# The transposed squares of a query half move into a score bank, and in five heads a projection unit moves ahead of the third scores

## The chip, the cores and the metric

The kernel runs on one core of one Trainium2 chip. The metric is the device time of one execution in microseconds; the median of three runs of the kernel before is 1301.42 us (1301.31 to 1301.54). TensorE is called PE here, VectorE DVE, ScalarE ACT, GpSimd POOL and SyncE SP. Each engine works through its own list of instructions in order and waits for the others by semaphores only.

## The reference, cut to what matters

Input is x with 1024 rows of 512 numbers, all in fp32. Attention has 32 query heads and 8 key/value heads of width 128, with a root-mean-square norm of q and k, a linear position bias per head and a causal mask. A feed-forward net of width 1792 with 4-bit weights and group scales runs on the same normalised rows, and the two results are combined.

```
xn = layernorm(x)
q, k, v = xn @ Wq.T, xn @ Wk.T, xn @ Wv.T            # 32, 8, 8 heads of 128
q, k = rmsnorm(q, q_norm_w), rmsnorm(k, k_norm_w)
scores = q @ k.T / sqrt(128) + slope[h] * (j - i)     # masked where j > i
s = (softmax(scores) @ v).reshape(1024, 4096) @ Wo.T
g = silu(down(silu(gate(xn)) * up(xn)))
out = x + s * g
```

## The kernel before, in words

Products keep fp32 accuracy by splitting each operand in a high and a low part (names ending in `_h` and `_l`) and adding three matmuls. ACT copies the high part out of a PSUM bank, DVE subtracts it from the bank and so makes the low part.

After a start (layer norm, first keys and queries) the feed-forward net runs until about 262 us. Then come the heads, 0 to 31, in eight groups of four; heads of one group share a key and a value. Head h is place j = h % 4 of group g = h // 4. Group 0 is called "first", group 7 "last", the six between "steady". Each engine's list of a head is written out by hand in a function `group(g, kind)`, one for PE (L1307 on), DVE (L941 on), ACT and POOL, and no scheduler changes it.

In a head, query rows come in eight tiles of 128, taken from tile 7 down to 0; idx 0 to 7 counts them in that order. For each tile PE makes scores (`scores`, L1118) into one of two score areas S[0] and S[1], each two banks wide, alternating by idx. DVE adds the bias and negates (`logits`, L829), ACT takes the exponential (`exp`, L575), DVE multiplies by the inverse sum (`normalise`, L843), PE transposes the result in one or two lots of up to four 128x128 blocks into one of two banks T[0] and T[1] (`lot`, L1101), and ACT (L565) and DVE (L820) write the high and low parts of a lot. PE then multiplies by the values (`values`, into a bank O). A half is 512 query rows: half 1 holds tiles 7 to 4, half 0 tiles 3 to 0. The query projection of a half (`qc0_j` and `qc1_j`), the values of a half (`v0_j` of the head before, `v1_j` of this head) and the output projection units (`w0_j` to `w3_j`, six matmuls each) take turns on the two banks O[0] and O[1].

The norm of q needs sums of squares along partitions. ACT squares a half of q into `sq`; PE transposes those four blocks (`squares`, L1162), DVE sums them (`mean_sq`, L862) and POOL makes inverse roots of them. Half 0 of this head is done inside `values` of v0_j, after nine of its twelve matmuls; half 1 of the next head is done late in this head.

Transposed parts are numbered in the order in which PE makes them (`PARTS`, `part_no`). PE waits at each part with `pe.wait_ge(tr_lo, no - 1)` (L1105, L1171): the part two before it must have been read by DVE for the last time. In the kernel before, the squares of half 0 are such a part in bank T[0], so the second lot of tile 7, in the same bank, waits until DVE has summed them. The same wait makes the first lot of tile 5 wait for the subtraction of tile 6's first lot, which is two parts before it.

A projection unit waits for its bank (the output two before it must be read) and for the outputs that it multiplies: `w0_j` with even j reads the half that `v0_j` of this same head has just given, so it waits for DVE's subtraction there (`v_lo`, L857); with odd j it doesn't.

The engines' lists of the heads, in short, from PE's (L1333 on):

```
q_proj(qc0_j) with lots(h-1, 0) and scores(h, 1) inside; values(v0_j) with the squares inside
lots(h, 7); scores(h, 2); w_unit(0); lot(h, 6, 0); w_unit(1); lot(h, 6, 1); scores(h, 3)
lot(h, 5, 0); q_proj(qc1) with lot(h, 5, 1) inside; scores(h, 4); ...
```

Beside it DVE has `logits(h,1)`, `q_lo` (the low part of the q half), `mean_sq`, `normalise(h,1)`, `v_lo`, `lot(h,7,0)`, `logits(h,2)`, `lot(h,7,1)`, the adding of w0_j (`project`), `normalise(h,2)`, `lot(h,6,0)`.

Of the kernel before, what the change touches and what calls it, by code (L numbers as in the profile page):

```python
# [37 lines left out]
QT = TOK // P  # L38
KT = DM // P
IT = HID // P  # L40
CH = 512
# [44 lines left out]
LOTS = [(t, n) for t in TILES for n in range(len(parts(t)))]  # L86
PARTS = ["ss0"] + LOTS[:LOTS.index((3, 0))] + ["ss1"] + LOTS[LOTS.index((3, 0)):]
LN_PARTS = QT + 1
assert len(PARTS) % 2 == 0

# [7 lines left out]
def part_no(h, key):  # L98

    return LN_PARTS + len(PARTS) * h + place_in_head(h, key)  # L100


# [97 lines left out]
def attention(nc, stack, keep, block, over, x, xT, wq, wkv, wo, slopes, qkw, mats, down_sc, y_dram, outT):  # L200
# [113 lines left out]
    def _(sp):  # L314
# [18 lines left out]
        def group(g, last=False):  # L333
            for j in range(PER):
                h = g * PER + j
                if last and j == PER - 1:

                    sp.wait_ge(out_ready, Places("last", g).n(f"qc0_{j}"))
                    sp.dma_start(x_late[1][:, :, :], xT[:, :, CH:TOK]).then_inc(x_late_in[1], 16)
                    sp.wait_ge(tr_ready, part_no(h, "ss0") + 1)  # L340
# [221 lines left out]
    def _(act):  # L562
        a_ = nc.scalar

        def lot(h, t, n):  # L565
            m = parts(t)[n][1]
            act.wait_ge(tr_ready, part_no(h, (t, n)) + 1)
            bank = T[place_in_head(h, (t, n)) % 2]
            a_.activation(pt_lot(pt_h, t, n), bank[:, 0:m * P].rearrange("p (k w) -> p k w", w=P),  # L569
                          ACT.Copy).then_inc(tr_hi, 1)  # L570
# [185 lines left out]
    def _(dve):  # L756
# [63 lines left out]
        def lot(h, t, n):  # L820
            m = parts(t)[n][1]
            dve.wait_ge(tr_hi, hi_no(h, (t, n)) + 1)
            bank = T[place_in_head(h, (t, n)) % 2]
            v_.tensor_tensor(pt_lot(pt_l, t, n), bank[:, 0:m * P].rearrange("p (k w) -> p k w", w=P),  # L824
                             f(pt_lot(pt_h, t, n)), ALU.subtract).then_inc(tr_lo, 1)
# [37 lines left out]
        def mean_sq(h, c, part, bank):  # L863
# [60 lines left out]
        mean_sq(0, 1, QT, T[1])  # L924
        mean_sq(0, 0, part_no(0, "ss0"), T[0])
        dve.wait_ge(kt_hi, 2)
# [8 lines left out]
        def group(g, kind):  # L935
# [7 lines left out]
            for j in range(PER):  # L943
# [12 lines left out]
                if j > 0:  # L956
                    normalise(h, 0)
                    logits(h, 1)
                    q_lo(at, f"qc0_{j}")
                elif prev:  # L960
# [3 lines left out]
                    normalise(h, 0)  # L964
                if prev:
                    mean_sq(h, 0, part_no(h, "ss0"), T[0])
                normalise(h, 1)
# [4 lines left out]
                lot(h, 7, 0)  # L972
                if prev:
                    logits(h, 2)
                    lot(h, 7, 1)
                else:
                    lot(h, 7, 1)
                    logits(h, 2)
                    lots(h, 6)
                if w:  # L980
                    project(at, f"w0_{j}", 0 + j % 2, kind == "first")
# [22 lines left out]
                if w and more and kind == "steady":  # L1004
                    project(at, f"w2_{j}", 4 + j % 2)
                if kind == "first" and not w:
                    q_lo(at, f"qc1_{nx}")
                lot(h, 4, 1)
                if w and more and kind != "steady":
                    project(at, f"w2_{j}", 4 + j % 2, kind == "first")  # L1010
                logits(h, 5)
                normalise(h, 5)
                if kind == "steady":
                    kv_copy(at, [f"kv{j}"], g + 1)
                if more:
                    mean_sq(h + 1, 1, part_no(h, "ss1"), T[place_in_head(h, "ss1") % 2])
                logits(h, 6)
# [61 lines left out]
    def _(pe):  # L1079
# [21 lines left out]
        def lot(h, t, n):  # L1101
# [4 lines left out]
            pe.wait_ge(tr_lo, no - 1)  # L1106
            bank = T[place_in_head(h, (t, n)) % 2]
            for k in range(m):
# [53 lines left out]
        def squares(hi, c, part, bank):  # L1162
# [58 lines left out]
        def first_kv(i, lows, between=None):  # L1221
# [15 lines left out]
            if True in lows:  # L1237
# [6 lines left out]
                if half == 1:  # L1244
# [18 lines left out]
                           for k in range(KT)]).then_inc(q0_ready, 1)  # L1263
        first_kv(4, (False, True))
        first_kv(5, (False, True), (6, 7))
        first_kv(6, (False, True))
# [5 lines left out]
        def rest_of_first_head():  # L1272
            pe.wait_ge(q0_free, 1)
            first_k_transposes(1)
            squares(pro.hi("qc1_0"), 1, QT, T[1])
            squares(q0_hi, 0, part_no(0, "ss0"), T[0])

# [4 lines left out]
        gate_up(0, 1, 0, first=True)  # L1282
        pe.wait_ge(tr_lo, LN_PARTS + 1)
        pe.wait_ge(out_free, pro.n("qc1_0"))
# [8 lines left out]
        def group(g, kind):  # L1293
# [12 lines left out]
            for j in range(PER):  # L1306
# [29 lines left out]
                def squares0(h=h, j=j):  # L1336
                    squares(at.hi(f"qc0_{j}"), 0, part_no(h, "ss0"), T[0])

                if prev:
                    values(at, f"v0_{j}", h - 1, None, {9: [squares0]})  # L1340
                lots(h, 7)
                scores(h, 2)
                if kind == "first" and j == 1:
                    kv_proj(at, "kv3", 1)
                w_unit(0)
                lot(h, 6, 0)
# [18 lines left out]
                def squares1(h=h, nx=nx):  # L1365
                    squares(at.hi(f"qc1_{nx}"), 1, part_no(h, "ss1"), T[place_in_head(h, "ss1") % 2])

# [426 lines left out]
```

## Time and profile before

| what | value |
|---|---|
| median of three runs | 1301.42 us |
| the profiled execution | 1302.0 us, span 1300.2 us |
| PE busy | 1281.2 us, 99% of the span |
| DVE, ACT, POOL busy | 75%, 50%, 55% |
| granted TensorE clock | 1.0 in all of the span |

The span runs from the first instruction to the last; 1.8 us of the profiled execution lie around it. PE is the engine whose time is the kernel's time. A busy PE is not the same as a PE at full pace: matmuls overlap, so a wait shows as an idle gap that is shorter than what it costs. In a timeline row "x4" after the name means four instructions of one kind merged in one row; the row's time is then that of all four. In brackets stands idle time of the engine before the row and what ended it.

### The profile page before, as it was taken

What the parts mean: (1) busy time and instruction counts of PE and PEld (TensorE: products, weight loads), DVE (VectorE), ACT (ScalarE), POOL (GpSimd) and SP (SyncE); (2) the same over time, 40 slices, a digit from 0 to 9 for tenths busy, and PEclk for the clock granted to TensorE, in tenths of its full rate; (3) what the DMA queues carried; (4) which work ended last, traced back from release to release, by engine and by line L of the source; (5) the groups of instructions that cost most, each with busy time, mean ns of one, the idle gap of its engine ahead of it and who ended that gap; (6) DMA issues with size and microseconds to landing.
All of it is one profiled execution on the core that took longest, in us unless ns stands there. A gap on an engine that the chain in (4) does not pass through costs nothing.

```text
span 1300.2 us, 21057 instructions
## 1 busy us (share of the span) xinstructions
PE 1281.2 (99%) x7141; PEld 1099.9 (85%) x7141; DVE 972.3 (75%) x2089; ACT 650.8 (50%) x1433; POOL 711.4 (55%) x758
## 2 busy tenths in 40 slices
PE   8999999999999999999999999999999999999998
PEld 7888888888888888888888888888888888888887
DVE  6555555578888777877787778777877787778887
ACT  4322222355565555555555555555555555555552
POOL 4855555535555455545554555455545554555486
PEclk9999999999999999999999999999999999999999
DMA  6554555110010000000100000001000000000211
GB/s 187 160 143 130 128 129 130 31 74 17 17 34 17 17 18 33 18 17 17 33 18 17 17 33 17 17 17 34 17 17 18 33 17 17 17 17 17 98 57 66
DMA packets 31965, 62.08 MB, mean 48 GB/s; under 512 B 3840, under 2 KB 4096, under 8 KB 31744
## 3 DMA queue, kind: packets, MB, share of 16 engines
q1 hardware_dynamic: 31872, 60.88, 16.2%
q8 instruction: 54, 0.88, 0.3%
q14 instruction: 39, 0.32, 0.1%
HBM read 56.67 MB, written 4.19 MB: 47 GB/s over the span
## 4 chain that ended last, share of the span: by engine, by line
PE 89%; DVE 6%; ACT 2%; issue 2%; POOL 1%; DMA 0%; DVEq 0%; POOLq 0%
PE O L1088 31%; PE O L1149 13%; PE S L1668 12%; PE T L1109 10%; PE S L1128 5%; PE S L1131 5%; PE S L1129 5%; DVE pb L840 2%; PE T L1171 2%; PE O L1682 1%; PE T L1682 1%; PE O L1684 1%; PE T L1684 1%; PE O L1683 1%; PE T L1683 1%
## 5 line engine op out<-in xcount | busy, mean ns | idle before, releaser
L437 POOL TENSOR_TENSOR pb<-rel,coef 128x1024 f32<-128x1024 f32 (+7 forms) x256 | 293.2, 1160 | 139.9 <-PE T L1109 134.6
L579 ACT ACTIVATE pb<-pb,low 128x1024 f32<-128x1024 f32 (+7 forms) x256 | 198.9, 777 | 182.4 <-DVE low L840 180.5
L569 ACT ACTIVATE pt_h<-T 128x512 fp32r<-128x512 f32 (+3 forms) x384 | 185.0, 486 | 119.0 <-PE T L1109 115.8
L824 DVE TENSOR_TENSOR pt_l<-T,pt_h 128x512 fp32r<-128x512 f32 (+3 forms) x384 | 209.7, 549 | 43.1 <-ACT pt_h L569 43.0
L840 DVE CUSTOM_DVE_ANT_0 pb<-S,pb,ninv 128x1024 f32<-128x1024 f32 (+7 forms) x256 | 207.4, 810 | 36.8 <-PE S L1131 31.9
L1109 PE MATMUL T<-ident,pb 128*128 128x128 f32 x1152 | 188.9, 273 | 10.6 <-DVE ssum L869 4.7
L849 DVE TENSOR_SCALAR pb<-pb,rinv 128x1024 f32<-128x1024 f32 (+7 forms) x256 | 174.5, 682 | 9.0
L1109 PEld LDWEIGHTS T<-ident,pb 128*128 128x128 f32 x1152 | 140.5, 140 | 47.9 <-issue 13.9
L1128 PE MATMUL S<-kT_h,q_h 128*128 128x512 f32 (+2 forms) x384 | 141.5, 369 | 0.0
L1149 PE MATMUL O<-pt_h,v_h 128*128 128x512 f32 (+2 forms) x384 | 140.7, 366 | 0.1
L414 POOL TENSOR_TENSOR inv<-ms,cst 128x4 f32<-128x4 f32 x64 | 76.3, 1192 | 112.3 <-DVE ms L872 112.3
L397 POOL TENSOR_TENSOR wo_l<-wo_in,wo_h 128x512 fp32r<-128x512 f32 x32 | 41.6, 1301 | 172.7 <-ACT wo_h L616 172.7
L1149 PE MATMUL O<-pt_h,v_l 128*128 128x512 f32 (+2 forms) x384 | 133.4, 348 | 0.0
L1149 PE MATMUL O<-pt_l,v_h 128*128 128x512 f32 (+2 forms) x384 | 132.8, 346 | 0.0
L1129 PE MATMUL S<-kT_l,q_h 128*128 128x512 f32 (+2 forms) x384 | 128.5, 342 | 0.0
L1131 PE MATMUL S<-kT_h,q_l 128*128 128x512 f32 (+2 forms) x384 | 110.8, 342 | 0.0
L1088 PE MATMUL O<-xh,wq_h 128*128 128x512 f32 x252 | 107.9, 428 | 0.0
L1088 PE MATMUL O<-oT_h,wo_h 128*128 128x512 f32 x254 | 106.4, 419 | 0.2 <-DVE oT_l L860 0.2
L1088 PE MATMUL O<-oT_h,wo_l 128*128 128x512 f32 x254 | 99.8, 393 | 0.0
L1088 PE MATMUL O<-oT_l,wo_h 128*128 128x512 f32 x254 | 99.7, 393 | 0.0
L1088 PE MATMUL O<-xh,wq_l 128*128 128x512 f32 x252 | 99.5, 395 | 0.0
L1088 PE MATMUL O<-xl,wq_h 128*128 128x512 f32 x252 | 99.1, 393 | 0.0
(177 smaller groups left out, 2899.3 us busy)
## 6 DMA issues: line engine op xcount, KB each, us to landing
wq_in<-in_wq SPq DMA_DIRECT2D x32, 256.0 KB, 2.8
wo_in<-in_wo SPq DMA_DIRECT2D x32, 256.0 KB, 2.6
stage<-in_wkv SPq DMA_DIRECT2D x8, 512.0 KB, 4.4
pb<-in_gate_w SPq DMA_DIRECT2D x14, 256.0 KB, 2.7
pb<-in_gate_z SPq DMA_DIRECT2D x14, 256.0 KB, 3.6
pb<-in_gate_s SPq DMA_DIRECT2D x14, 256.0 KB, 5.1
pb<-in_up_w SPq DMA_DIRECT2D x14, 256.0 KB, 5.3
pb<-in_up_z SPq DMA_DIRECT2D x14, 256.0 KB, 6.2
```

The lines of the kernel that those rows point to most:

```text
L437: g_.tensor_tensor(pbuf(idx, t), rel[:, TOK - w:TOK], coef[:, t:t + 1].to_broadcast([P, w]), ALU.mult).then_inc(bias_ready, 1)
L569: a_.activation(pt_lot(pt_h, t, n), bank[:, 0:m * P].rearrange("p (k w) -> p k w", w=P), ACT.Copy).then_inc(tr_hi, 1)
L579: a_.activation(pbuf(idx, t), pbuf(idx, t), ACT.Exp, bias=low[:, idx:idx + 1], scale=-1.0, accum_out=rsum[:, idx:idx + 1]).then_inc(exps_r ...
L824: v_.tensor_tensor(pt_lot(pt_l, t, n), bank[:, 0:m * P].rearrange("p (k w) -> p k w", w=P), f(pt_lot(pt_h, t, n)), ALU.subtract).then_inc( ...
L840: v_.tensor_tensor_reduce(out=pbuf(idx, t), in0=S[idx % 2][:, BASE[t]:BASE[t] + (t + 1) * P], in1=pbuf(idx, t), scale=ninv[:, t:t + 1], sc ...
L849: v_.tensor_scalar(pbuf(idx, t), pbuf(idx, t), rinv[:, idx:idx + 1], None, ALU.mult).then_inc(probs_ready, 1)
L1088: ins = mm(out, a, b, start=(n == 0), stop=(n == 3 * len(terms) - 1))
L1109: ins = nc.tensor.transpose(bank[:, k * P:(k + 1) * P], pbuf(idx, t)[:, (k0 + k) * P:(k0 + k + 1) * P], ident[:, :])
L1128: mm(out, q[:, qs], kT_h[:, k0:k0 + w], start=True, stop=False)
L1129: mm(out, q[:, qs], kT_l[:, k0:k0 + w], start=False, stop=False)
L1131: ins = mm(out, q[:, qs], kT_h[:, k0:k0 + w], start=False, stop=True)
L1149: ins = mm(o, v[:, kt, :], pt[:, a:a + w], start=(kt + i == 0), stop=(kt == n - 1 and i == 2))
```

## The change

The squares of half 0 in heads 1 to 31 go to bank S[0][:, 0:512] in place of T[0], with semaphores of their own: `sq_tr` (PE has transposed) and `sq_sum` (DVE has summed). The squares wait for the logits of idx 0, and the third scores (idx 2, which write S[0]) wait for `sq_sum`. A head then has 13 parts, not 14, so the T banks alternate across heads. In heads 2, 3 and 29 to 31 (`late`) the unit w0_j stands ahead of the third scores on PE, and on DVE `lot(h,7,1)` and the adding of w0_j stand ahead of `logits(h,2)`. In heads 1 to 3 and 29 to 31 DVE sums the squares ahead of `q_lo`. In heads 0 and 1 `q_lo` of the next half 1 moves from ahead of `lot(h,4,1)` to behind `logits(h,5)`. In the start, the transposes of rows tiles 6 and 7 move from `first_kv(5)` into `first_kv(4)`.

```diff
-PARTS = ["ss0"] + LOTS[:LOTS.index((3, 0))] + ["ss1"] + LOTS[LOTS.index((3, 0)):]
-LN_PARTS = QT + 1
+PARTS = LOTS[:LOTS.index((3, 0))] + ["ss1"] + LOTS[LOTS.index((3, 0)):]
+LN_PARTS = QT + 2
+def part_bank(part):
+    return (part + 1) % 2
+    SQ_BANK = S[0][:, 0:CH]
...
+        def mean_sq0(h):
+            cs = slice(0, CT)
+            dve.wait_ge(sq_tr, h)
+            v_.tensor_reduce(out=ssum[:, cs], in_=SQ_BANK.rearrange("p (k w) -> p k w", w=P),
+                             axis=mybir.AxisListType.X, op=ALU.add).then_inc(sq_sum, 1)
+            dve.wait_ge(sq_sum, h)
+            v_.tensor_scalar(ms[:, cs], ssum[:, cs], HD * RMS_EPS, None, ALU.add).then_inc(ms_ready, 1)
...
                     logits(h, 1)
+                    if kind != "steady":
+                        mean_sq0(h)
                     q_lo(at, f"qc0_{j}")
...
-                if prev:
-                    mean_sq(h, 0, part_no(h, "ss0"), T[0])
+                if prev and (j == 0 or kind == "steady"):
+                    mean_sq0(h)
...
-                if prev:
+                late = (kind == "first" and j >= 2) or (last and j > 0)
+                if late:
+                    lot(h, 7, 1)
+                    project(at, f"w0_{j}", 0 + j % 2, kind == "first")
+                    logits(h, 2)
+                elif prev:
                     logits(h, 2)
                     lot(h, 7, 1)
...
-                if kind == "first" and not w:
-                    q_lo(at, f"qc1_{nx}")
                 lot(h, 4, 1)
...
                 logits(h, 5)
+                if kind == "first" and not w:
+                    q_lo(at, f"qc1_{nx}")
...
+            if idx == 2 and h > 0:
+                pe.wait_ge(sq_sum, h)
...
+        def squares_of_half_0(at, h, j):
+            pe.wait_ge(out_hi, at.hi(f"qc0_{j}"))
+            pe.wait_ge(logits_ready, h * QT + 1)
+            for k in range(CT):
+                ins = nc.tensor.transpose(SQ_BANK[:, k * P:(k + 1) * P], sq[:, k * P:(k + 1) * P], ident[:, :])
+            ins.then_inc(sq_tr, 1)
...
-        first_kv(4, (False, True))
-        first_kv(5, (False, True), (6, 7))
+        first_kv(4, (False, True), (6, 7))
+        first_kv(5, (False, True))
...
                 lots(h, 7)
+                late = (kind == "first" and j >= 2) or (last and j > 0)
+                if late:
+                    w_unit(0)
                 scores(h, 2)
...
-                w_unit(0)
+                if not late:
+                    w_unit(0)
```

PE's list in head 29, from the transposes of tile 7 on; T is the transpose bank, S a score area, O the bank of projections, `pb` the probabilities. Before:

```order
5439 L1109 MATMUL T<-ident,pb 128x128 [waits tr_lo,probs_ready]
5440 L1109 MATMUL T<-ident,pb 128x128 x3
5441 L1128 MATMUL S<-kT_h,q_h 128x512 [waits logits_ready]
5442 L1129 MATMUL S<-kT_l,q_h 128x512
5443 L1128 MATMUL S<-kT_h,q_h 128x256
5444 L1129 MATMUL S<-kT_l,q_h 128x256
5445 L1131 MATMUL S<-kT_h,q_l 128x512
5446 L1131 MATMUL S<-kT_h,q_l 128x256
5447 L1088 MATMUL O<-oT_h,wo_h 128x512 [waits out_free,wo_split]
```

And in the changed kernel:

```order
5439 L1129 MATMUL T<-ident,pb 128x128 [waits tr_lo,probs_ready]
5440 L1129 MATMUL T<-ident,pb 128x128 x3
5441 L1108 MATMUL O<-oT_h,wo_h 128x512 [waits out_free,wo_split]
5442 L1108 MATMUL O<-oT_l,wo_h 128x512
5443 L1108 MATMUL O<-oT_h,wo_l 128x512
5444 L1108 MATMUL O<-oT_h,wo_h 128x512
5445 L1108 MATMUL O<-oT_l,wo_h 128x512
5446 L1108 MATMUL O<-oT_h,wo_l 128x512
5447 L1150 MATMUL S<-kT_h,q_h 128x512 [waits sq_sum,logits_ready]
```

The six matmuls of the unit (L1088 before, L1108 now) have gone ahead of the six of the third scores, and the scores wait for one semaphore more.

DVE's list in head 29, from the last read of the second logits' sums on; the reduce writes `ssum`, `s_acc` takes the projection unit, and the ISA row of width 768 is the third logits. Before:

```order
1807 L855 TENSOR_TENSOR q_l<-O,q_h 128x512
1808 L869 TENSOR_REDUCE ssum<-T 128x4
1809 L872 TENSOR_SCALAR ms<-ssum 128x4
1810 L846 RECIPROCAL rinv<-rsum 128x1
1811 L849 TENSOR_SCALAR pb<-pb,rinv 128x896
1812 L860 TENSOR_TENSOR oT_l<-O,oT_h 128x512
1813 L824 TENSOR_TENSOR pt_l<-T,pt_h 128x4x128
1814 L840 ISA pb,low<-S,pb,ninv 128x768
1815 L840 ISA low 128x1
1816 L824 TENSOR_TENSOR pt_l<-T,pt_h 128x4x128
1817 L898 TENSOR_TENSOR s_acc<-O,s_acc 128x512
```

And in the changed kernel:

```order
1805 L882 TENSOR_REDUCE ssum<-S 128x4
1806 L885 TENSOR_SCALAR ms<-ssum 128x4
1807 L860 TENSOR_TENSOR q_l<-O,q_h 128x512
1808 L851 RECIPROCAL rinv<-rsum 128x1
1809 L854 TENSOR_SCALAR pb<-pb,rinv 128x896
1810 L865 TENSOR_TENSOR oT_l<-O,oT_h 128x512
1811 L829 TENSOR_TENSOR pt_l<-T,pt_h 128x4x128 x2
1812 L911 TENSOR_TENSOR s_acc<-O,s_acc 128x512
1813 L845 ISA pb,low<-S,pb,ninv 128x768
1814 L845 ISA low 128x1
1815 L851 RECIPROCAL rinv<-rsum 128x1
```

The reduce has gone ahead of `q_l`, and two instructions have gone ahead of the third logits, which now stand right in front of the reciprocal that needs their exponential.

DVE's list late in head 0, around the low part of the next head's q half 1; the row of width 128 is the second lot of tile 4, the ISA row of width 384 the sixth logits. Before:

```order
169 L849 TENSOR_SCALAR pb<-pb,rinv 128x512
170 L855 TENSOR_TENSOR q_l<-O,q_h 128x512
171 L824 TENSOR_TENSOR pt_l<-T,pt_h 128x128
172 L840 ISA pb,low<-S,pb,ninv 128x384
173 L840 ISA low 128x1
174 L846 RECIPROCAL rinv<-rsum 128x1
```

And in the changed kernel:

```order
169 L854 TENSOR_SCALAR pb<-pb,rinv 128x512
170 L829 TENSOR_TENSOR pt_l<-T,pt_h 128x128
171 L845 ISA pb,low<-S,pb,ninv 128x384
172 L845 ISA low 128x1
173 L860 TENSOR_TENSOR q_l<-O,q_h 128x512
174 L851 RECIPROCAL rinv<-rsum 128x1
```

The subtraction `q_l` has moved behind the logits; head 1 has the same move.

## Rows read from the trace of the kernel before

**Rows 1.** The page's busy times: engine, us (share of span), instructions.

```profile
PE 1281.2 (99%) x7141; PEld 1099.9 (85%) x7141; DVE 972.3 (75%) x2089; ACT 650.8 (50%) x1433; POOL 711.4 (55%) x758
```

**Rows 2.** The page's groups, PE's transposes: busy us, mean ns | idle before.

```profile
L1109 PE MATMUL T<-ident,pb 128*128 128x128 f32 x1152 | 188.9, 273 | 10.6 <-DVE ssum L869 4.7
```

**Rows 3.** Waits of the whole span: us in total, times, longest us.

```profile
PEld O L1088 <- DVE oT_l L860: 3.6, 16, 0.6
```

**Rows 4.** Timeline of head 9 (j = 1, steady): start us, us, what.

```profile
552.31 0.69 DVE L869 TENSOR_REDUCE ssum<-T 128x4 f32<-128x512 f32 x1 [0.21 <-PE T L1171]
552.48 1.30 PE L1109 MATMUL T<-ident,pb 128*128 128x128 f32 x8
...
557.97 0.68 DVE L824 TENSOR_TENSOR pt_l<-T,pt_h 128x512 fp32r<-128x512 f32 x1
...
559.10 0.60 PE L1109 MATMUL T<-ident,pb 128*128 128x128 f32 x4
```

**Rows 5.** Timeline of head 10 (j = 2, steady).

```profile
586.10 0.68 DVE L860 TENSOR_TENSOR oT_l<-O,oT_h 128x512 fp32r<-128x512 f32 x1
...
586.93 0.47 PE L1088 MATMUL O<-oT_h,wo_h 128*128 128x512 f32 x1
```

**Rows 6.** Timeline of head 29 (j = 1, last group).

```profile
1202.06 0.68 DVE L855 TENSOR_TENSOR q_l<-O,q_h 128x512 fp32r<-128x512 f32 x1
...
1202.24 0.60 PE L1109 MATMUL T<-ident,pb 128*128 128x128 f32 x4
1202.67 0.68 DVE L869 TENSOR_REDUCE ssum<-T 128x4 f32<-128x512 f32 x1
...
1203.49 0.63 PE L1109 MATMUL T<-ident,pb 128*128 128x128 f32 x4 [0.66 <-DVE ssum L869]
...
1205.45 1.01 DVE L840 CUSTOM_DVE_ANT_0 pb<-S,pb,ninv 128x768 f32<-128x768 f32 x1
...
1206.50 0.94 ACT L579 ACTIVATE pb<-pb,low 128x768 f32<-128x768 f32 x1 [0.69 <-DVE low L840]
...
1207.58 0.15 DVE L846 RECIPROCAL rinv<-rsum 128x1 f32<-128x1 f32 x1
...
1208.31 0.68 DVE L824 TENSOR_TENSOR pt_l<-T,pt_h 128x512 fp32r<-128x512 f32 x1
...
1209.44 0.60 PE L1109 MATMUL T<-ident,pb 128*128 128x128 f32 x4
```

**Rows 7.** Timeline of head 30 (j = 2, last group).

```profile
1233.79 0.48 PE L1128 MATMUL S<-kT_h,q_h 128*128 128x512 f32 x1
...
1234.16 0.68 DVE L860 TENSOR_TENSOR oT_l<-O,oT_h 128x512 fp32r<-128x512 f32 x1
...
1234.99 0.47 PE L1088 MATMUL O<-oT_h,wo_h 128*128 128x512 f32 x1
...
1235.36 1.01 DVE L840 CUSTOM_DVE_ANT_0 pb<-S,pb,ninv 128x768 f32<-128x768 f32 x1
...
1236.45 0.60 PE L1109 MATMUL T<-ident,pb 128*128 128x128 f32 x4
...
1238.22 0.69 DVE L824 TENSOR_TENSOR pt_l<-T,pt_h 128x512 fp32r<-128x512 f32 x1
...
1239.51 0.60 PE L1109 MATMUL T<-ident,pb 128*128 128x128 f32 x4
```

**Rows 8.** Timeline late in head 0, and at tile 7 of head 1.

```profile
283.47 0.68 DVE L855 TENSOR_TENSOR q_l<-O,q_h 128x512 fp32r<-128x512 f32 x1
...
284.07 0.28 DVE L824 TENSOR_TENSOR pt_l<-T,pt_h 128x128 fp32r<-128x128 f32 x1
...
284.49 0.63 PE L1109 MATMUL T<-ident,pb 128*128 128x128 f32 x4 [0.88 <-DVE pt_l L824]
...
299.81 0.63 PE L1109 MATMUL T<-ident,pb 128*128 128x128 f32 x4 [0.83 <-DVE ssum L869]
```

**Rows 9.** Timeline of the start, PE at the first keys of tile 6.

```profile
25.41 0.36 PE L1233 MATMUL O<-w_h,xh 128*128 128x256 f32 x1 [0.60 <-DVE xl L777]
```

More of the change, by code:

```diff
@@ L86 @@
 LOTS = [(t, n) for t in TILES for n in range(len(parts(t)))]
-PARTS = ["ss0"] + LOTS[:LOTS.index((3, 0))] + ["ss1"] + LOTS[LOTS.index((3, 0)):]
-LN_PARTS = QT + 1
-assert len(PARTS) % 2 == 0
+PARTS = LOTS[:LOTS.index((3, 0))] + ["ss1"] + LOTS[LOTS.index((3, 0)):]
+LN_PARTS = QT + 2
 def place_in_head(h, key):
@@ L251, in attention @@
     tr_ready, tr_hi, tr_lo = sem("tr_ready"), sem("tr_hi"), sem("tr_lo")
+    sq_tr, sq_sum = sem("sq_tr"), sem("sq_sum")
     out_ready, out_hi, out_free = keep["out_ready"], sem("out_hi"), keep["out_free"]
@@ L339, in group @@
                     sp.dma_start(x_late[1][:, :, :], xT[:, :, CH:TOK]).then_inc(x_late_in[1], 16)
-                    sp.wait_ge(tr_ready, part_no(h, "ss0") + 1)
+                    sp.wait_ge(sq_tr, h)
                     sp.dma_start(sq[:, :], y_dram[:, 6 * CH:8 * CH]).then_inc(y_in_sq, 16)
@@ L567, in lot @@
             act.wait_ge(tr_ready, part_no(h, (t, n)) + 1)
-            bank = T[place_in_head(h, (t, n)) % 2]
+            bank = T[part_bank(part_no(h, (t, n)))]
             a_.activation(pt_lot(pt_h, t, n), bank[:, 0:m * P].rearrange("p (k w) -> p k w", w=P),
@@ L822, in lot @@
             dve.wait_ge(tr_hi, hi_no(h, (t, n)) + 1)
-            bank = T[place_in_head(h, (t, n)) % 2]
+            bank = T[part_bank(part_no(h, (t, n)))]
             v_.tensor_tensor(pt_lot(pt_l, t, n), bank[:, 0:m * P].rearrange("p (k w) -> p k w", w=P),
@@ L924, in _ @@
         mean_sq(0, 1, QT, T[1])
-        mean_sq(0, 0, part_no(0, "ss0"), T[0])
+        mean_sq(0, 0, QT + 1, T[0])
         dve.wait_ge(kt_hi, 2)
@@ L979, in group @@
                     lots(h, 6)
-                if w:
+                if w and not late:
                     project(at, f"w0_{j}", 0 + j % 2, kind == "first")
@@ L1015, in group @@
                 if more:
-                    mean_sq(h + 1, 1, part_no(h, "ss1"), T[place_in_head(h, "ss1") % 2])
+                    mean_sq(h + 1, 1, part_no(h, "ss1"), T[part_bank(part_no(h, "ss1"))])
                 logits(h, 6)
@@ L1106, in lot @@
             pe.wait_ge(tr_lo, no - 1)
-            bank = T[place_in_head(h, (t, n)) % 2]
+            bank = T[part_bank(no)]
             for k in range(m):
@@ L1275, in rest_of_first_head @@
             squares(pro.hi("qc1_0"), 1, QT, T[1])
-            squares(q0_hi, 0, part_no(0, "ss0"), T[0])
+            squares(q0_hi, 0, QT + 1, T[0])
         gate_up, y_units, steps = feed.pe(pe)
@@ L1282, in _ @@
         gate_up(0, 1, 0, first=True)
-        pe.wait_ge(tr_lo, LN_PARTS + 1)
+        pe.wait_ge(tr_lo, LN_PARTS)
         pe.wait_ge(out_free, pro.n("qc1_0"))
@@ L1336, in squares0 @@
                 def squares0(h=h, j=j):
-                    squares(at.hi(f"qc0_{j}"), 0, part_no(h, "ss0"), T[0])
+                    squares_of_half_0(at, h, j)
                 if prev:
@@ L1365, in squares1 @@
                 def squares1(h=h, nx=nx):
-                    squares(at.hi(f"qc1_{nx}"), 1, part_no(h, "ss1"), T[place_in_head(h, "ss1") % 2])
+                    squares(at.hi(f"qc1_{nx}"), 1, part_no(h, "ss1"), T[part_bank(part_no(h, "ss1"))])
                 now = [f"kv{j}"] * (kind == "steady")
```

## The prediction

> **What bounds the kernel now.** I read the page's busy times first, then the groups of PE, then the waits, then the timeline of single heads. PE is busy for 99% of the span [rows 1], so time can only be won where PE waits, and every delay of PE counts in full unless a later wait takes it up. The longest idle time of PE in one group is that before the transposes of probabilities, 10.6 us, of which the page names DVE's sum of squares for 4.7 [rows 2]. That sum is the wait that the change takes away. The timeline shows it in each head: in a steady head as eight transposes that take 1.30 us [rows 4], where four without a wait take 0.60 and each has a mean of 0.273 [rows 2, 6], so that the step from one to the next is (0.60 - 0.27)/3 = 0.11 and eight should take 0.60 + 4 x 0.11 = 1.04; in head 29 as an open gap of 0.66 [rows 6]. The second thing that the waits show is that PE's weight loads for projection units wait for `oT_l` sixteen times [rows 3]. This wait sits right behind the one that goes, and it decides how much of the gain is kept.
>
> **Steady heads, j odd (12 heads, 5 to 27).** The stall costs 1.30 - 1.04 = 0.26 us. The sum is now wanted four transposes later, by the third scores. In head 9 the reduce ends at 552.31 + 0.69 = 553.00; a DVE result reaches PE 0.15 us later (in head 10 `oT_l` ends at 586.78 and the unit that needs it starts at 586.93 [rows 5]), so at 553.15. PE would come to the scores at 552.48 + 8 x 0.11 = 553.36 at the latest. The wait is hidden, by about 0.1 to 0.2 us. Next comes the first lot of tile 5, at 559.10, which needs the subtraction that ends at 557.97 + 0.68 = 558.65, in PE's view 558.80 [rows 4]: 0.30 of slack for a PE that is 0.26 early. DVE's own chain starts at the squares and is not moved. So 0.26 is kept: 12 x 0.26 = 3.1, I take 3.0 us of gain. If the new wait bites in full, it is 0.
>
> **Heads with j even (13 heads, 4 to 28).** Here w0 needs `v_lo` of this head. In head 10 it starts at 586.93, exactly 0.15 behind the end of `oT_l` [rows 5], and the waits count sixteen such cases [rows 3]. DVE comes to `v_lo` by way of the reduce and the second normalise, whose places do not change. So PE gets to w0 earlier and waits longer there: gain 0. The Trainium skill (Perfetto Trace Analysis, Optimization Strategy) tells the reader to find the gaps on the engine that limits and to make the dependency behind each gap start sooner or complete faster. By that rule these 13 gaps are worth 0.26 each, 3.4 us more; rows 5 speak against it, since the dependency behind the next wait ends when it did.
>
> **Head 1.** The gap of 0.83 goes [rows 8]. DVE now sums ahead of `q_lo`, the third scores come after all eight transposes, and no unit w0 exists. Gain 0.8, or 0 if the next lot waits for as long.
>
> **Heads 0 and 1, late.** PE waits 0.88 for the second lot of tile 4, behind `q_lo` on DVE [rows 8]. With `q_lo` moved, that subtraction starts at 283.47 and not at 284.07, 0.60 sooner, and the logits behind it too; `q_lo` then lies in the time in which DVE waits for an exponential. Gain 2 x 0.6 = 1.2; from 0 to 1.8 if the whole gap went.
>
> **Start.** PE waits 0.60 for the split of row tile 6 [rows 9]. Its transposes move 12 matmuls forward, which closes the gap if one matmul takes more than 0.60/12 = 0.05 us; the one in that row takes 0.36, overlaps included. Gain 0.6, between 0 (if the transposes' own input is late) and 0.75. What follows is PE's own chain, so I let it count.
>
> **Heads 3, 29 and 31 (j odd, unit ahead of scores).** In head 29 the reduce takes `q_lo`'s place at 1202.06 and `q_lo` ends about 0.68 + 0.1 + 0.68 later, 1203.53; w0 needs its bank, so it can start at 1203.68. The eight transposes from 1202.24 end at 1203.1. A new wait of 0.6 takes the place of the old gap of 0.66 [rows 6]; with w0 (1.46, from 1234.99 to 1236.45 in rows 7) the scores start at 1205.15 and end near 1206.4. That alone would still be a small gain. But on DVE the third logits stood at 1205.45 and now have two instructions of 0.6 (the step of a row of 0.68) ahead of them: 1206.65, no later for PE's sake. Their exponential follows 1.05 behind, the reciprocal 2.13 behind (1206.50 and 1207.58 against 1205.45 [rows 6]). Before, the two instructions filled that time; now DVE stands idle in it. The reciprocal comes at 1208.78, 1.2 late, and with it the subtraction of tile 6's first lot: 1208.31 + 1.2 = 1209.51, its end 1210.19, for PE 1210.34. The first lot of tile 5 stood at 1209.44. PE loses 0.9, and nothing of the old gap is left as a gain. Three heads: +2.7.
>
> **Heads 2 and 30 (j even, unit ahead of scores).** Here w0 cannot start before `v_lo`: 1234.16 + 0.68 + 0.15 = 1234.99, where it starts today [rows 7]. The scores, which filled PE's time until then (1233.79 to 1234.99, 1.20), now come behind it, from 1236.45 to about 1237.65; the logits follow at 1237.85 in place of 1235.36, 2.5 late. The subtraction of tile 6's first lot moves from 1238.22 to 1240.72, ends at 1241.40, and PE's lot of tile 5 goes from 1239.51 to 1241.55: 2.0 lost. Two heads at 2.04: +4.1.
>
> **The sum.** Gains 3.0 + 0.8 + 1.2 + 0.6 = 5.6; losses 2.7 + 4.1 = 6.8, I take 6.9 because head 31 is followed by work that waits for DVE again. Net +1.3. Against the profiled execution's own 1302.0 us (span 1300.2 and 1.8 around it) that is 1303.3; that execution was 0.6 above the median of the runs, so the median goes from 1301.42 to 1302.7. What a measurement of this kernel can tell from no change is about 0.2%, 2.6 us, so I forecast no visible change, on the slow side. The bounds: if no late head lost anything, 1301.4 - 5.6 = 1295.8; if the odd heads and the start gained nothing and the losses were as worked out, 1301.4 - 2.0 + 6.9 = 1306.3.
>
> **Rivals.**
> *The late heads cost little.* If DVE made up its delay before the first lot of tile 5, only the order of unit and scores would remain: about 0.2 gained in each of heads 3, 29, 31 and 1.05 lost in heads 2 and 30 (1237.5 against 1236.45 at tile 6), +1.5 in all, so 1301.4 - 5.6 + 1.5 = 1297.3. For it: DVE is busy for only 75% of the span [rows 1]. Against: its idle time lies elsewhere in the head, and from the reciprocal to that subtraction it has none. Chance 0.20.
> *The whole gap goes.* All of the 10.6 us before the transposes, and the start's 0.6, give 1290.2. Against it: the waits for `oT_l` that follow. This is the time that the rule of the Trainium skill named above (Perfetto Trace Analysis, Optimization Strategy) points at. Chance 0.05.
> *The sum's wait moves and stays.* In the 12 odd heads the slack at the third scores is 0.1 to 0.2 us. If the sum reaches PE later than that, from 553.36 on in head 9, the scores wait where the lot waited, at a price of up to 0.26 a head. The 3.0 of gain are gone and the late heads' loss stands alone: 1305.7, slower than before. For it: the slack is as small as one step of DVE. Against: the reduce keeps its place and its 0.69. Chance 0.25.
> *The forecast itself*, 1300.5 to 1304.5 as its own range: chance 0.50.
>
> **Chances and range.** The change is faster by over 0.2% below 1298.8 and slower above 1304.0. The forecast puts 0.40 within and 0.10 slower; the cheap late heads 0.15 faster and 0.05 within; the whole gap 0.05 faster; the moved wait 0.22 slower and 0.03 within. That is 0.20 faster, 0.48 the same, 0.32 slower. The range 1297.0 to 1306.5 leaves out the whole gap, nearly half of the cheap late heads and a quarter of the moved wait, a little under 0.2.
>
> **What would show it.** In the changed profile the eight transposes of tile 7 should be one piece of about 1.04 us in every steady head, with no wait for `ssum`. Units w0 with even j should wait longer for `oT_l`, by some 0.25 each, and heads with j even should follow each other as far apart as now. In heads 29 and 30 the reciprocal of the third tile should have an idle time of about 1.1 us before it that ACT's exponential ends, and the first lot of tile 5 should wait for `pt_l`. Head 0 should lose 0.6 before the first lot of tile 3. The forecast is wrong if that lot of tile 5 doesn't wait in heads 2, 3 and 29 to 31, or if the third scores wait for the sum in the odd heads.

## The result and the profile after

The changed kernel takes 1305.03 us (median of 12 runs, 1303.20 to 1305.89), the kernel before 1301.41 us in 12 runs beside it (1301.13 to 1301.63). The ratio is 1.0026, with a 95% interval of 1.0018 to 1.0034: 3.6 us slower, a little more than the 0.2% that can be told from no change. The forecast was 1302.7 with a range of 1297.0 to 1306.5. The side was right, the size too small by 2.3 us: no visible change was forecast, and this one lies above the 1304.0 that the prediction took as the edge of slower. The profiled execution took 1305.42 us with a span of 1303.6, 3.4 above the span of before.

One thing stands out before any row: the runs of before lie within 0.5 us, those of the changed kernel within 2.7. Five of them, with a mean granted TensorE clock of 1.000, took 1303.2 to 1304.7; the seven with 0.997 to 0.999 took 1304.9 to 1305.9, and the medians of the two are 1.4 apart.

The page's busy times, PE's group of transposes of probabilities, and one line of the waits (us in total, times, longest) answer to [rows 1 to 3]:

```profile
PE 1279.7 (98%) x7141; PEld 1101.2 (84%) x7141; DVE 970.7 (74%) x2089; ACT 646.8 (50%) x1433; POOL 702.4 (54%) x758
L1129 PE MATMUL T<-ident,pb 128*128 128x128 f32 x1152 | 183.5, 273 | 9.2 <-DVE pt_l L829 6.5
PEld O L1108 <- DVE oT_l L865: 10.6, 16, 2.2
```

The sum of squares is no longer what the transposes wait for. Their idle time fell from 10.6 only to 9.2, because the subtraction `pt_l` has taken the sum's place, and the weight loads' wait for `oT_l` grew from 3.6 to 10.6 over the same sixteen places.

In the steady heads the rows are what was forecast. Head 9 (j odd, first four rows) and head 10 (j even) answer to [rows 4, 5]:

```profile
552.69 0.69 DVE L860 TENSOR_TENSOR q_l<-O,q_h 128x512 fp32r<-128x512 f32 x1 [0.28 <-ACT sq L591]
553.59 0.69 DVE L882 TENSOR_REDUCE ssum<-S 128x4 f32<-128x512 f32 x1 [0.21 <-PE S L1200]
553.76 1.03 PE L1129 MATMUL T<-ident,pb 128*128 128x128 f32 x8
554.55 0.47 PE L1150 MATMUL S<-kT_h,q_h 128*128 128x512 f32 x1
...
587.07 0.68 DVE L865 TENSOR_TENSOR oT_l<-O,oT_h 128x512 fp32r<-128x512 f32 x1
...
587.90 0.47 PE L1108 MATMUL O<-oT_h,wo_h 128*128 128x512 f32 x1 [0.18 <-DVE oT_l L865]
```

The eight transposes are one piece of 1.03, and head 9's third scores follow with no idle time. In head 10 the unit now stands 0.18 idle and starts 0.15 behind the end of `oT_l` (587.75), as before.

Head 29 answers to [rows 6]; here w0 stands ahead of the scores:

```profile
1201.33 0.69 DVE L860 TENSOR_TENSOR q_l<-O,q_h 128x512 fp32r<-128x512 f32 x1
...
1202.07 0.50 PE L1108 MATMUL O<-oT_h,wo_h 128*128 128x512 f32 x1 [0.36 <-DVE q_l L860]
...
1205.12 1.00 DVE L845 CUSTOM_DVE_ANT_0 pb<-S,pb,ninv 128x768 f32<-128x768 f32 x1
...
1207.22 0.16 DVE L851 RECIPROCAL rinv<-rsum 128x1 f32<-128x1 f32 x1 [1.09 <-ACT pb L584]
1207.42 0.62 DVE L854 TENSOR_SCALAR pb<-pb,rinv 128x768 f32<-128x768 f32 x1
...
1208.79 0.63 PE L1129 MATMUL T<-ident,pb 128*128 128x128 f32 x4 [1.00 <-DVE pt_l L829]
```

This trace runs 1.57 ahead of before at the head's first transposes. With 1.57 added the logits stand at 1206.69, the reciprocal at 1208.79 and the lot of tile 5 at 1210.36; the prediction had 1206.65, 1208.78 and 1210.34.

Head 30 answers to [rows 7]; it runs 0.63 ahead of before:

```profile
1234.40 0.47 PE L1108 MATMUL O<-oT_h,wo_h 128*128 128x512 f32 x1 [1.84 <-DVE oT_l L865]
...
1236.89 0.60 PE L1129 MATMUL T<-ident,pb 128*128 128x128 f32 x4
...
1237.23 1.02 DVE L845 CUSTOM_DVE_ANT_0 pb<-S,pb,ninv 128x768 f32<-128x768 f32 x1 [0.49 <-PE S L1153]
...
1241.05 0.63 PE L1129 MATMUL T<-ident,pb 128*128 128x128 f32 x4 [0.97 <-DVE pt_l L829]
...
1243.43 0.61 POOL L442 TENSOR_TENSOR pb<-rel,coef 128x256 f32<-128x256 f32 x1 [2.44 <-PE T L1129]
...
1243.96 1.68 DVE L854 TENSOR_SCALAR pb<-pb,rinv 128x640 f32<-128x640 f32 x1
1244.00 1.29 POOL L501 TENSOR_TENSOR s_acc<-s_acc,stage 128x512 f32<-128x512 f32 x1
...
1245.69 0.66 PE L1129 MATMUL T<-ident,pb 128*128 128x128 f32 x4 [0.34 <-DVE pb L854]
```

The logits come at 1237.86 in before's time (forecast 1237.85) and the lot of tile 5 at 1241.68 (forecast 1241.55). The last four rows were not in the prediction: the fourth normalise, 2.6 later in before's time than it was, now starts beside POOL, which goes from one instruction straight to the add, and takes 1.68. In the kernel before it took 0.87:

```profile
1241.95 0.87 DVE L849 TENSOR_SCALAR pb<-pb,rinv 128x640 f32<-128x640 f32 x1
```

Head 2 has what nobody looked for. PE in stretches of head 2 (us, busy and count, granted clock, DMA share, GB/s), then w0's first matmul, the next lot, and the normalise behind it:

```profile
322.00:326.00 4.00, 3.77 (x27) 1.00 0.00 0
326.00:328.00 2.00, 0.28 (x1) 1.00 0.00 0
328.00:329.00 1.00, 1.00 (x5) 0.78 0.00 0
329.00:330.00 1.00, 1.00 (x4) 0.50 0.00 0
330.00:331.00 1.00, 1.00 (x5) 0.50 0.34 117
331.00:332.00 1.00, 1.00 (x5) 0.52 0.69 217
332.00:334.00 2.00, 2.00 (x14) 1.00 0.29 95
```

```profile
327.72 0.47 PE L1108 MATMUL O<-oT_h,wo_h 128*128 128x512 f32 x1 [1.95 <-DVE oT_l L865]
...
331.63 0.76 PE L1129 MATMUL T<-ident,pb 128*128 128x128 f32 x4
...
334.33 1.16 DVE L854 TENSOR_SCALAR pb<-pb,rinv 128x768 f32<-128x768 f32 x1
```

PE waits 1.95 us for `oT_l`, and about 0.8 us after it starts again the granted clock falls from 1.00 to 0.50, which is 1.2 GHz, for about 3 us. The same instructions, from w0's first matmul to the next lot, take 2.49 in head 30 (1234.40 to 1236.89) and 3.91 here (327.72 to 331.63): the price is 1.4 us. The third normalise of this head then takes 1.16 beside a POOL row (334.25 to 335.08), where it took 0.62 in the kernel before.

Last, head 0's late lot, which answers to [rows 8]; its wait of 0.88 is 0.28:

```profile
282.71 0.63 PE L1129 MATMUL T<-ident,pb 128*128 128x128 f32 x4 [0.28 <-DVE pt_l L829]
```

How far each transpose of the changed kernel stands from its twin of before gives a ledger of the 3.4 us between the two spans. From head 2 on a head counts from the lot of tile 3 of the head before to its own. A minus is a gain:

| Part | forecast | between the traces |
|---|---|---|
| start, to head 0 | -0.6 | -1.17 |
| heads 0 and 1, late | -1.2 | -1.20 |
| head 1, tile 7 to 5 | -0.8 | -0.86 |
| 12 steady heads, j odd | -3.0 | -3.2 (0.27 each) |
| 13 heads, 4 to 28, j even | 0 | -0.2 (each within 0.05) |
| heads 3, 29, 31 | +2.8 (0.1 of it for head 31) | +0.94, +0.94, +1.33 = +3.2 |
| heads 2, 30 | +4.1 | +4.1, +2.7 = +6.8 |
| sum | +1.3 | +3.4 |

### The profile page after: what moved, and what is told of

It reads as the page before. It is cut to its first block, busy times and chain, and to the rows that moved or that the text cites. A ratio compares the mean times of both kernels' runs of the same rounds, so it can differ in the third digit from the quotient of the medians.

```text
span 1303.6 us, 21088 instructions
## 1 busy us (share of the span) xinstructions
PE 1279.7 (98%) x7141; PEld 1101.2 (84%) x7141; DVE 970.7 (74%) x2089; ACT 646.8 (50%) x1433; POOL 702.4 (54%) x758
## 4 chain that ended last, share of the span: by engine, by line
PE 85%; DVE 9%; ACT 2%; issue 2%; POOL 1%; DMA 0%; DVEq 0%; POOLq 0%
PE O L1108 30%; PE O L1171 13%; PE S L1701 12%; PE T L1129 8%; PE S L1150 4%; PE S L1153 4%; PE S L1151 4%; DVE pb L845 2%; DVE pb L854 2%; ACT pb L584 1%; DVE pt_l L829 1%; PE T L1717 1%; PE O L1717 1%; PE O L1715 1%; PE T L1715 1%
## 5 line engine op out<-in xcount | busy, mean ns | idle before, releaser
L574 ACT ACTIVATE pt_h<-T 128x512 fp32r<-128x512 f32 (+3 forms) x384 | 181.4, 486 | 113.8 <-PE T L1129 112.1
L1129 PE MATMUL T<-ident,pb 128*128 128x128 f32 x1152 | 183.5, 273 | 9.2 <-DVE pt_l L829 6.5
L419 POOL TENSOR_TENSOR inv<-ms,cst 128x4 f32<-128x4 f32 x64 | 65.3, 1020 | 111.3 <-DVE ms L877 111.3
L1108 PE MATMUL O<-oT_h,wo_h 128*128 128x512 f32 x254 | 106.8, 420 | 7.4 <-DVE oT_l L865 4.9
L1108 PE MATMUL O<-xh,wq_h 128*128 128x512 f32 x252 | 107.9, 428 | 0.0
L851 DVE RECIPROCAL rinv<-rsum 128x1 f32<-128x1 f32 x256 | 40.6, 159 | 80.5 <-ACT pb L584 80.3
L1108 PE MATMUL O<-oT_h,wo_l 128*128 128x512 f32 x254 | 100.2, 394 | 0.0
L1108 PE MATMUL O<-oT_l,wo_h 128*128 128x512 f32 x254 | 100.0, 394 | 0.0
L1108 PE MATMUL O<-xh,wq_l 128*128 128x512 f32 x252 | 99.5, 395 | 0.0
```

The source lines that it names most:

```text
L1108: ins = mm(out, a, b, start=(n == 0), stop=(n == 3 * len(terms) - 1))
L1129: ins = nc.tensor.transpose(bank[:, k * P:(k + 1) * P], pbuf(idx, t)[:, (k0 + k) * P:(k0 + k + 1) * P], ident[:, :])
```

## Experiments

The theory: the order of w0 and the third scores in five heads is the whole loss, and all the rest of the change is a gain. The main rival: those heads lose because the sum now stands ahead of `q_lo`. Each kernel ran five rounds or more beside the kernel before, whose medians were 1301.25 to 1301.60.

**Without the order in the five heads.**

```diff
-late = (kind == "first" and j >= 2) or (last and j > 0)
+late = False          # on DVE and on PE
```

> The changed kernel, but in heads 2, 3 and 29 to 31 the unit w0 stands behind the third scores again, on PE and on DVE. Everything else of the change stays. Theory (the order in these five heads is the loss, and the rest of the change is a gain): the heads 2, 3, 29, 30 and 31 grew by 4.1, 0.9, 0.9, 2.7 and 1.3 us between the two traces, 10.0 in all, and these go; where they go, the sum's old wait stays gone in the three odd ones, another 0.3 to 0.8 each. 1305.0 - 10.0 - 0.9 to 2.4 = 1292.6 to 1294.1. Rival 1 (the loss in these heads comes from the sum standing ahead of q_lo on DVE, which stays here): q_lo is 0.8 late in them whatever the unit does, the first lot of tile 5 still waits, and the time stays at 1300 to 1304. Rival 2 (half of it is a clock that falls by itself): 1297 to 1300, with runs still spread over 2 us and more.

Measured 1294.86 (1294.43 to 1294.90), ratio 0.9950 with 0.9937 to 0.9964. The theory holds: with the order gone, the change gains 6.4 us. The spread is gone with it. The time is 0.8 above the expected range: in this trace heads 3, 29 and 31 are 0.24, 0.25 and 0.15 shorter than before, where 0.3 to 0.8 each had been added.

**The order alone.** The kernel before, with nothing but `late` put in, on both engines.

> The kernel before, with one part of the change alone: in heads 2, 3 and 29 to 31 the unit w0 stands in front of the third scores on PE, and on DVE the second lot of tile 7 and the adding of w0 stand in front of the third logits. The squares stay in the transposes' bank. Theory (that order is the loss by itself): the third logits come 1.2 late in the odd heads and 2.5 late in the even ones, as in the changed kernel, so the loss is 7 to 10 us: 1308.5 to 1311.5. Rival 1 (the order only costs because the sum stands ahead of q_lo): w0 finds q_lo done here, the loss is under 3: 1301.4 to 1304.4.

Measured 1311.49 (1311.37 to 1312.40), 10.2 slower than before, at the upper end of the theory. The sum ahead of `q_lo` has no part in it. The two halves add up: 1294.86 + 1311.49 - 1301.25 = 1305.10, and the changed kernel has 1305.03.

**The order in three heads, and in four.** `late = h in (3, 29, 31)`, and `late = h in (3, 29, 30, 31)`.

> The changed kernel with w0 ahead of the third scores in heads 3, 29 and 31 alone; heads 2 and 30 have the old order. Theory: the three odd heads cost 0.9 to 1.3 each against the kernel before and 1.2 to 2.0 each against the old order there, so this is 4 to 6 us above the kernel without any such head, 1297 to 1299.5; PE waits in w0 are 0.35 to 0.6 at most, so its clock stays at 1.000 and the runs lie within 0.6 us of each other. Rival 2 (a clock that falls by itself): runs spread over 2 us and more, some with a mean clock below 1.000.

> The changed kernel with the old order in head 2 alone; heads 3, 29, 30 and 31 keep w0 ahead of the third scores. Theory (the wait of 1.95 us for oT_l in head 2 is followed by a stretch at 1.2 GHz that costs 1.3 us in some runs): head 2's 4.1 us go, with some tenths more, 1300.3 to 1301.2, and the runs lie within 0.6 us of each other. Theory with head 30 (its wait of 1.85 us does the same in some runs, as clocks of 0.997 and 0.998 suggest): still a spread of 1 to 1.5 us. Rival 2 (the clock has nothing to do with these waits): the spread stays 2.7 us.

Measured 1298.29 (1298.08 to 1298.61) and 1301.61 (1300.98 to 1302.82). So, against the kernel without the order, the three odd heads cost 3.4, head 30 costs 3.3 and head 2 another 3.4 (1305.03 - 1301.61), of the 10.2. With the odd heads alone the spread is 0.5; with head 30 it is 1.8; with head 2 it is 2.7. The expectation for four heads missed a little: head 30 costs more than its 2.7 in the traces. Four of the eleven runs, with a mean clock of 0.998 or 0.999, took 1301.96 to 1302.82, the other seven 1300.98 to 1301.83, so some runs probably pay for the clock in head 30 too; no trace of such a run of this kernel shows it. The trace that there is has a wait of 1.83 there and a full clock behind it:

```profile
1230.60 0.47 PE L1108 MATMUL O<-oT_h,wo_h 128*128 128x512 f32 x1 [1.83 <-DVE oT_l L865]
```

In the trace of the order alone it was head 30 in which the clock fell, behind a wait of 0.96 that followed another of 0.69:

```profile
1238.06 0.63 PE L1114 MATMUL T<-ident,pb 128*128 128x128 f32 x4 [0.69 <-DVE ssum L869]
1239.65 0.47 PE L1093 MATMUL O<-oT_h,wo_h 128*128 128x512 f32 x1 [0.96 <-DVE oT_l L860]
```

```profile
1238.00:1240.00 2.00, 0.98 (x6) 1.00 0.00 0
1240.00:1241.00 1.00, 1.00 (x5) 0.63 0.00 0
1241.00:1242.00 1.00, 1.00 (x4) 0.50 0.06 16
1242.00:1243.00 1.00, 1.00 (x5) 0.50 0.72 184
1243.00:1244.00 1.00, 1.00 (x7) 0.66 0.21 78
```

**PE's order alone, and DVE's order alone.** In the changed kernel, `late = False` on DVE for the first, on PE for the second.

> The changed kernel with PE's order as changed (w0 ahead of the third scores in heads 2, 3 and 29 to 31), but on DVE the old order in these heads: third logits, then the second lot of tile 7, then the adding of w0. Theory (PE's order alone makes the loss: the logits wait for scores that end behind w0, and DVE's order matters little since the two instructions then lie in the wait for the exponential): 1304.4 to 1305.8, the same runs below a clock of 1.000. Rival 1 (the step of the prediction as it was put, that the two instructions of 0.6 ahead of the logits make them late): the heads lose under 0.3 each, 1295 to 1298.

> The other half: PE keeps the third scores ahead of w0 in all heads, but on DVE the second lot of tile 7 and the adding of w0 stand ahead of the third logits in heads 2, 3 and 29 to 31. Theory (DVE's order alone makes nearly the same loss, since the adding waits for w0's last matmul, which is behind the scores): in head 29 the scores end near 1204.3, w0 1.46 later, the adding ends at 1206.5 and the logits come then, 1.0 to 1.1 late against 1.2; three heads lose 1.0 each. In heads 2 and 30 w0 ends where it ended, the logits follow the adding 1.8 late and not 2.5: 2.0 each. 1294.9 + 3 + 4 = 1301.9, range 1300.5 to 1303; PE never waits for over 1 us there, so the runs lie within 0.6. Rival 1 (PE's order is all of it): 1294.7 to 1296.

Measured 1304.71 (1303.49 to 1305.42) and 1305.09 (1303.00 to 1305.56): either order by itself makes the whole loss. For PE's order that was expected; for DVE's I was 3 us short, and its runs spread over 2.6 and not 0.6. In head 29 with PE's order alone the logits wait for scores that come behind the unit, with DVE's alone they stand behind an adding that waits for the unit. The first fence is DVE with PE's order, the second with DVE's:

```profile
1204.53 1.02 DVE L845 CUSTOM_DVE_ANT_0 pb<-S,pb,ninv 128x768 f32<-128x768 f32 x1 [0.94 <-PE S L1153]
...
1206.68 0.15 DVE L851 RECIPROCAL rinv<-rsum 128x1 f32<-128x1 f32 x1
```

```profile
1204.24 0.68 DVE L911 TENSOR_TENSOR s_acc<-O,s_acc 128x512 f32<-128x512 f32 x1
1204.84 1.00 DVE L845 CUSTOM_DVE_ANT_0 pb<-S,pb,ninv 128x768 f32<-128x768 f32 x1
...
1206.95 0.17 DVE L851 RECIPROCAL rinv<-rsum 128x1 f32<-128x1 f32 x1 [1.10 <-ACT pb L584]
```

In the first, the two instructions that the prediction saw moved lie behind the logits again and fill the wait for the exponential (the reciprocal has no idle time), and it helps little, since the logits are late: heads 3 and 29 lose 0.76 and 0.77 in that trace, and 0.94 each with both orders. Two things I had not worked out for DVE's order: POOL and the clock. In heads 2 and 30 of its trace the third normalise takes 1.34 and 1.29 beside POOL rows, where it took 0.62 in the kernel before. At the lot of tile 5 in head 2 PE then waits 2.71, and the clock falls as it starts again:

```profile
334.63 1.09 PE L1129 MATMUL T<-ident,pb 128*128 128x128 f32 x4 [2.71 <-DVE pt_l L829]
```

```profile
331.00:334.00 3.00, 0.93 (x7) 1.00 0.34 87
334.00:335.00 1.00, 0.37 (x2) 0.78 0.00 0
335.00:336.00 1.00, 1.00 (x6) 0.50 0.00 0
336.00:337.00 1.00, 1.00 (x4) 0.50 0.00 0
337.00:338.00 1.00, 1.00 (x3) 0.51 0.00 0
```

**The slack of the moved sum.** On the kernel without the order (1294.86), the sum stands one step later in the steady heads:

```diff
-mean_sq0(h)
 normalise(h, 1)
+mean_sq0(h)
```

> The same base of 1294.9 us, but in all 25 steady heads the sum of half 0 stands behind the second normalise on DVE, 0.7 to 0.8 us later. It sizes the slack of the new wait at the third scores. Theory (slack 0.1 to 0.2 in the odd heads): 12 odd heads lose 0.5 to 0.65 each; in the even ones w0 waits for oT_l anyway, which hides 0.3 of it, so 13 lose 0.2 to 0.35: 1294.9 + 6 to 7.8 + 2.6 to 4.5 = 1303.5 to 1307. Rival (the moved sum has slack of a whole normalise or more, and the change would have gained with any order): 1294.5 to 1297.

Measured 1310.33 (1310.30 to 1310.40), 15.5 slower and beyond the theory's 12. The waits of that kernel have it in one row, 24 waits of at most 0.8 for the sum at the third scores, one in each head of the steady groups (head 28 belongs to the last one), where the changed kernel has none. The timeline of its head 7 stands below that row:

```profile
PE S L1152 <- DVE ssum L882: 14.9, 24, 0.8
```

```profile
483.12 0.69 DVE L860 TENSOR_TENSOR q_l<-O,q_h 128x512 fp32r<-128x512 f32 x1 [0.28 <-ACT sq L591]
...
484.93 0.69 DVE L882 TENSOR_REDUCE ssum<-S 128x4 f32<-128x512 f32 x1
...
485.77 0.47 PE L1152 MATMUL S<-kT_h,q_h 128*128 128x512 f32 x1 [0.56 <-DVE ssum L882]
```

From `q_lo` to the sum it is 1.81 here and was 0.90 in head 9 above, so the sum is 0.91 late, and an odd head grows by 0.81 between the two traces: the slack at the third scores is 0.1. A head with j = 2 grows by about 0.4 and one with j = 0 by about 0.7, since part of the new wait is taken out of w0's. The rival of the prediction in which the sum's wait moves and stays was one small step of DVE away.

**The start and q_lo, undone one at a time** on the kernel without the order:

```diff
-first_kv(4, (False, True), (6, 7))
-first_kv(5, (False, True))
+first_kv(4, (False, True))
+first_kv(5, (False, True), (6, 7))
```

```diff
+if kind == "first" and not w:
+    q_lo(at, f"qc1_{nx}")
 lot(h, 4, 1)
 ...
 logits(h, 5)
-if kind == "first" and not w:
-    q_lo(at, f"qc1_{nx}")
```

> The same base of 1294.9 us with the transposes of row tiles 6 and 7 back at their old place in the start, so one part of the change alone is undone. Theory (the wait of 0.60 for the split of tile 6 comes back; what follows is PE's own chain): 0.6 to 1.0 slower, 1295.5 to 1295.9. Rival (the first feed-forward step waits for something else, and the start's gain never reached the end): 1294.7 to 1295.1.

> The same base of 1294.9 us with q_lo of half 1 back ahead of the second lot of tile 4 in heads 0 and 1. Theory: PE's wait before the lots of tile 3 grows by 0.60 in each of the two heads, 1.2 slower, 1295.9 to 1296.3. Rival (the next head takes up the difference at its first lot): 1294.7 to 1295.3.

Measured 1295.69 and 1295.70: 0.83 and 0.84 slower. Both gains are real. For `q_lo` the runs fall short of the theory (1295.9 to 1296.3). The traces show the expected 1.2 in heads 0 and 1, but there the start of that execution was 0.31 earlier; between traces with the same start it scatters by 0.6. Where the other 0.4 of the runs went is not shown.

**What holds the even heads.** On the same kernel, in steady heads with j even:

```diff
+v_lo(at, f"v0_{j}", (j - 1) % PER)
 normalise(h, 1)
-v_lo(at, f"v0_{j}", (j - 1) % PER)
```

> The changed kernel with the old order of unit and scores in heads 2, 3 and 29 to 31 (1294.9 us), and in the 13 steady heads with j even DVE's v_lo stands ahead of the second normalise. Theory (in those heads the gain is lost to w0's wait for oT_l, which is late because the normalise stands ahead of it): the copy that v_lo needs ends at 456.5 in head 6 and v_lo starts at 457.2, so oT_l comes about 0.6 earlier, the loss of 0.30 to 0.34 before w0 goes, 13 x 0.31 = 4.1: 1290.3 to 1291.5. Rival 1 (the next wait behind, the first lot of tile 5 with its slack of about 0.4, or the first lot of tile 6 behind the later normalise, takes it up): 1294 to 1295.2. Rival 2 (DVE's idle time before v_lo delays the third logits and the heads grow): 1295.5 to 1298.

Measured 1293.20 (1293.01 to 1293.26), 1.7 faster and not 4.1. The edit reaches 12 heads, not the 13 that I had counted. The six with j = 0 keep 0.31 each. Heads with j = 2 gain 0.4 at w0 and give it back: at the first lot of tile 5 in head 6, where PE has an idle time of 0.08, and one lot later. There rival 1 is right: `oT_l` was the next wait, and tile 5 is the one behind it.

**The same in all even heads,** heads 2 and 30 too, with the small sum of k's squares one place later:

> The changed kernel with the old order of unit and scores, v_lo ahead of the second normalise in all heads with j even (heads 2 and 30 too), and the small sum of k's squares (0.07 us) behind the first lot of tile 6 with j = 2. Theory (without the last two it was 1293.2; in heads 2 and 30 w0 waits 0.8 to 0.9 for oT_l, of which 0.6 goes until the first lot of tile 5 takes the rest, 0.3 to 0.6 each; the small sum gives 0.06 in 6 heads): 1291.8 to 1292.6. Rival (these heads too have the next wait right behind): 1292.9 to 1293.4.

Measured 1293.27 (1292.92 to 1293.74): the rival in its number. In heads 2 and 30 the 0.4 gained at w0 is lost at the lots of tiles 5 and 4, and more than that: the two heads are 0.20 and 0.48 longer than in the trace of the run above. Their fourth normalise now meets POOL and takes 1.35 and 1.69, in place of 0.56 and 0.85. Head 28, which this edit reaches too and which has j = 0, is 0.38 shorter, so the equal medians hide a gain and a loss. The edit in the heads with j = 0 alone, head 28 among them, was not run. The best version that was run is therefore 1293.2 us, 0.6% faster than before (ratio 0.9937, 0.9923 to 0.9950): the change without its order in the five heads, and `v_lo` ahead of the second normalise in the steady heads with j even.

## Why the prediction was right, and where it was too small

The time lies in the range (1297.0 to 1306.5), but 0.5 above the forecast's own 1300.5 to 1304.5. An estimate from runs and traces says where the 2.3 us came from: the parts outside the five heads gained about 5.8 (the 6.4 above less the 0.64 by which heads 3, 29 and 31 are shorter than before in that trace) against a forecast of 5.6, and the five heads lost about 9.5 (10.2 less the same 0.64) against 6.9.

**Steady heads, j odd.** Right. 0.27 each against 0.26, no wait for the sum, and the slack that the prediction put at 0.1 to 0.2 is shown to be small by the sum that was moved on.

**Steady heads, j even.** Right: 0.0. The rule of the Trainium skill (Perfetto Trace Analysis, Optimization Strategy), to find the gaps and make the dependency behind each start sooner, would have given 3.4 us here. The trace agrees with the rule only one wait at a time: the gap went, and w0 waits 0.18 for `oT_l` instead. Making that dependency sooner too brought 1.7 of the 4.1 expected.

**Start, heads 0 and 1.** Right in kind. The start gave 0.8 by the runs, where I took 0.6 and had 0.75 as the bound. The two late waits gave 1.20 between the traces, as forecast, and 0.84 by the runs. Head 1 gained 0.86 against 0.8.

**Heads 3, 29 and 31.** Right step by step in head 29, to 0.04 us for the logits, the reciprocal and the lot of tile 5. Head 31 lost 1.33, where the margin I added was 0.1. One part of the reasoning was more than needed: the prediction put the lateness on the two DVE instructions moved ahead of the logits. The runs show that PE's order alone does the same.

**Heads 2 and 30.** This is the term that was mis-sized: 2.04 each, measured 3.4 and 3.3 by the runs, which is 2.6 more in all and covers the miss. The mechanism and its times up to the lot of tile 5 were right in head 30 (2.17 there in the trace). Two things were left out. The delay moves a DVE normalise beside POOL: in head 30 the fourth takes 1.68 in place of 0.87, for 0.5 more at tile 4, where the working had stopped at tile 5; in head 2 the third takes 1.16 in place of 0.62, already ahead of tile 5. And the wait for `oT_l`, which the scores no longer cover, was priced as a wait alone, while in some executions PE runs at 1.2 GHz after it, for 1.4 more.

**The rivals.** *The late heads cost little* and *the whole gap goes* fell. *The sum's wait moves and stays* gave 1305.7, near the measured time, but by another way: the 12 heads kept their gain. The nearness is chance.

## What to carry to other kernels

When a filler is pulled ahead of the work that starts a chain through three engines, count the whole chain that it delays, to where it meets the engine that limits, and then one lot further. Where two engines each follow a written order, moving the filler on either one can be enough to delay the chain; here undoing it on one repaired almost nothing (1304.71 and 1305.09 against 1305.03). A change with several parts is worth taking apart even where the sum is near zero: here 6.4 us of gain lay under 10 us of loss.

## What was not expected of the hardware

The granted clock fell to 0.50 behind short waits of an engine that was busy for 98% of the span. It fell behind waits of 1.95 (head 2; PE busy for 0.28 of the 2.00 us in that row), of 1.94 (head 2, PE's order alone; 0.50 from 327.57 to 331.00 there), of 0.69 and 0.96 close together (head 30, the order alone; 0.98 of 2.00) and of 2.71 (head 2, DVE's order alone; 0.93 of 3.00). It did not fall in every execution: behind the waits of 1.84 and 1.83 in head 30 shown above the clock stayed at 1.00, for the first of them in this row:

```profile
1234.00:1236.00 2.00, 1.60 (x7) 1.00 0.03 8
```

What decides between the two was not tried. In the changed kernel the runs with the lower mean clock took 1.4 longer by their medians, which is the price that the trace shows, so a spread that a change brings is itself a row to read. A mean clock of 0.999 alone does not prove such a fall: the trace of the kernel with `v_lo` first in all even heads has that mean, and in it the clock is lower only in the last 2 us (0.57 from 1289.50 on), when PE has no work left.

The second is DVE beside POOL. The normalise of 128x640 in head 30 took 1.68, while a larger one, 128x768, took 0.62 in head 29. When the long one began, at 1243.96, POOL was at one instruction (1243.43 to 1244.04) and went straight on to the add that ended at 1245.29; the normalise ended 0.35 behind that. The 0.87 of the kernel before ended 0.35 behind a POOL row too (1242.47). The Trainium skill (SBUF — State Buffer, SBUF: two separate sides) says that one of the two is blocked until the other's instruction ends, and does not share; the trace agrees, since both times DVE ends just behind POOL. Why DVE came in between two POOL instructions in the kernel before, and here only behind the second, is open.
